# A two-of-eight mixture of experts over all tokens, rewritten as 23 one-expert tiles of 256 sorted token slots

### Which function is being tuned?

```python
def _moe(x, gW, gb, W1, b1, W2, b2):
    xf = x.reshape(-1, d)
    gates = jax.nn.softmax(xf @ gW + gb, axis=-1)
    top2_scores, top2_idx = jax.lax.top_k(gates, 2)
    w = (jax.nn.one_hot(top2_idx, NUM_EXPERTS, dtype=xf.dtype) * top2_scores[..., None]).sum(1)
    h = jax.nn.relu(jnp.einsum('nd,edf->enf', xf, W1) + b1[:, None, :])
    y = jnp.einsum('enf,efd->end', h, W2) + b2[:, None, :]
    out = jnp.einsum('ne,end->nd', w, y)
    return out.reshape(B, T, d)
attn_out = _attention(src, Wq, bq, Wk, bk, Wv, bv, Wo, bo)
x = _ln(src + attn_out, ln1_g, ln1_b)
ff = _moe(x, gW, gb, W1, b1, W2, b2)
return _ln(x + ff, ln2_g, ln2_b)
```

### Which lines change?

`experts_stage` goes and `sparse_stage` takes its place. All 8 experts' weights are loaded ahead, into SBUF. After norm and routing, each token's row (256 values, 8 weights and its row number) is stored twice by indirect DMA into `sorted_0`, one store for each of 16 token tiles and 2 choices. 23 tiles of 256 slots follow; each is loaded, transposed, split in high and low parts, and sent through the one expert that the tile belongs to, whose weights are split anew on ScalarE (high) and VectorE (low). ScalarE scales the result, and GpSimd adds it by indirect DMA to `sum_even` or `sum_odd` in HBM, which hold the residual and the biases' share at the start. Then both arrays are read back, added, and normed in four groups. The sorted list and the arrays are cleared by DMA during the attention ahead.

```diff
+ROUTED_0, TOP_0 = 8, 2
+TILES_0 = (SEQS * TOK * TOP_0 + ROUTED_0 * (SLOTS - 1)) // SLOTS
...
-def experts_stage(nc, sems, io, res, ident, eps, name, n_exp, n_routed, chunks, gated, acc, store, out=None):
+def sparse_stage(nc, sems, io, res, ident, eps, acc, all_up, all_dn, b_up, weights_in, weights_count):
...
+            for b in range(NX):
+                sp.wait_ge(base_added, b + 1)
+                there = sums[0][SLOTS + b * SLOTS:SLOTS + (b + 1) * SLOTS, :]
+                sp.dma_start(there.rearrange("(h p) d -> p h d", p=P), acc[:, H * b:H * (b + 1), :]).then_inc(base_out, 16)
+            sp.wait_ge(slots_out, 16 * SEQS * TOP_0)
+            for j in range(T):
+                after(sp, t_full, NX + j - RING + 1 if j >= RING else 0)
+                after(sp, w_slot_ready, j - RING + 1)
+                there = in_slots[j * SLOTS:(j + 1) * SLOTS, :].rearrange("(i p) d -> p i d", p=P)
+                sp.dma_start(xs[:, j % RING], there).then_inc(slot_in[j % RING], 16)
+            for n in range(2):
+                sp.wait_ge(added[n], 16 * H * ((T + 1 - n) // 2))
+            for g in range(GROUPS):
+                rows = slice(SLOTS + g * GT, SLOTS + (g + 1) * GT)
+                of = slice(g * TPG, (g + 1) * TPG)
+                for n, there in enumerate((x_src[:, of, 0:D], odd_sums[:, of, :])):
+                    sp.dma_start(there, sums[n][rows, :].rearrange("(h p) d -> p h d", p=P)).then_inc(sums_in[g], 16)
...
+            pool.wait_ge(consts_in, 16 * CONSTS)
+            scaled = lambda n, tiles: ln[:, n:n + 1, :].to_broadcast([P, tiles, D])
+            for x in range(NX):
+                rows = x_src[:, H * x:H * (x + 1), 0:D]
+                pool.wait_ge(xn_ready, x + 1)
+                pool.tensor_tensor(rows, rows, scaled(0, H), ALU.mult)
                 pool.drain()
+                pool.tensor_tensor(rows, rows, scaled(1, H), ALU.add).then_inc(x_ready, 1)
+            for g in range(GROUPS):
+                rows = res[:, g * TPG:(g + 1) * TPG, :]
+                last = pool.tensor_tensor(rows, rows, scaled(3, TPG), ALU.add)
+            last.then_inc(res_bias_added, 1)
+            pool.wait_ge(slots_ready, 1)
+            for t in range(SEQS):
+                for n in range(TOP_0):
+                    pool.indirect_dma_start(in_slots, bass.IndirectOffsetOnAxis(
+                        ap=slot[:, t * TOP_0 + n:t * TOP_0 + n + 1].bitcast(U32), axis=0), x_src[:, t, :],
+                        None).then_inc(slots_out, 16)
+            pool.wait_ge(base_out, 16 * NX)
+            for j in range(T):
+                pool.wait_ge(y_ready, j + 1)
+                after(pool, added[j % 2], 16 * H * (j // 2))
+                for i in range(H):
+                    pool.indirect_dma_start(sums[j % 2], bass.IndirectOffsetOnAxis(
+                        ap=to_row[:, j % 8, i:i + 1].bitcast(U32), axis=0), y[:, j % 3, i, :], None,
+                        compute_op=ALU.add).then_inc(added[j % 2], 16)
...
+            def up_weights(j):
+                numbers[j] = act.value_load(expert[0:1, j:j + 1], min_val=0, max_val=R - 1)
+                after(act, up_full, 2 * (j - 1))
+                act.activation(up_hi[:, j % 2], all_up[:, bass.ds(numbers[j], 1)].rearrange("p o k n -> p (o k) n"),
+                               ACT.Copy).then_inc(up_hi_ready, 1)
+            def down_weights(j):
+                after(act, dn_full, j - 1)
+                act.activation(dn_hi[:, j % 2], all_dn[:, bass.ds(numbers[j], 1)].rearrange("p o k n -> p (o k) n"),
+                               ACT.Copy).then_inc(dn_hi_ready, 1)
+            def hidden(j):
+                for f in range(NF):
+                    if f % 2 == 0:
+                        act.wait_ge(up_full, 2 * j + f // 2 + 1)
+                    if f == 0:
+                        after(act, h_lo_ready, j)
+                        after(act, dn_full, j - 1)
+                    src = up_ps[:, 2 * (j % 2) + f // 2, f % 2 * SLOTS:(f % 2 + 1) * SLOTS]
+                    bias = b_up[:, bass.ds(numbers[j], 1), f]
+                    act.activation(h[:, f, :], src, ACT.Relu, bias=bias)
+                    last = act.activation(h_hi[:, j % 2, f, :], src, ACT.Relu, bias=bias)
+                last.then_inc(h_hi_ready, 1)
+            def scale(j):
+                act.wait_ge(dn_full, j + 1)
+                act.wait_ge(w_slot_ready, j + 1)
+                after(act, added[(j - 3) % 2], 16 * H * ((j - 3) // 2 + 1) if j >= 3 else 0)
+                for i in range(H):
+                    last = act.activation(y[:, j % 3, i, :], dn_ps[:, j % 2, i * D:(i + 1) * D], ACT.Copy,
+                                          scale=w_slot[:, j % 4, i:i + 1])
+                last.then_inc(y_ready, 1)
+            up_weights(0)
+            up_weights(1)
+            high_part(NX)
+            for j in range(T + 1):
+                if j + 1 < T:
+                    high_part(NX + j + 1)
+                if j < T:
+                    down_weights(j)
+                    hidden(j)
+                if j + 2 < T:
+                    up_weights(j + 2)
+                if j:
+                    scale(j - 1)
...
+            for g in range(GROUPS):
+                of = slice(g * TPG, (g + 1) * TPG)
+                dve.wait_ge(sums_in[g], 32)
+                dve.tensor_tensor(acc[:, of, :], x_src[:, of, 0:D], odd_sums[:, of, :], ALU.add)
+                statistics(group_tiles(g), var2_ready)
+                if g:
+                    last_norm(g - 1)
+            last_norm(GROUPS - 1)
...
+            def up(j):
+                pe.wait_ge(x_lo_ready, NX + j + 1)
+                pe.wait_ge(up_lo_ready, j + 1)
+                after(pe, h_hi_ready, j - 1)
+                for f in range(NF):
+                    last = product(up_ps[:, 2 * (j % 2) + f // 2, f % 2 * SLOTS:(f % 2 + 1) * SLOTS], KD,
+                                   lambda kc, a: (up_hi, up_lo)[a][:, j % 2, kc, f * P:(f + 1) * P],
+                                   lambda kc, b: (x_hi, x_lo)[b][:, (NX + j) % 2, kc, :])
+                    if f % 2:
+                        last.then_inc(up_full, 1)
+            def down(j):
+                pe.wait_ge(h_lo_ready, j + 1)
+                pe.wait_ge(dn_lo_ready, j + 1)
+                after(pe, y_ready, j - 1)
+                for i in range(H):
+                    last = product(dn_ps[:, j % 2, i * D:(i + 1) * D], NF,
+                                   lambda f, a: (h_hi, h_lo)[a][:, j % 2, f, i * P:(i + 1) * P],
+                                   lambda f, b: (dn_hi, dn_lo)[b][:, j % 2, f, :])
+                last.then_inc(dn_full, 1)
+            for x in range(NX):
+                turn(x)
+                if x:
+                    route(x - 1)
+            route(NX - 1)
+            count()
+            biases()
+            turn(NX)
+            for j in range(T + 1):
+                if j + 1 < T:
+                    turn(NX + j + 1)
+                if j < T:
+                    up(j)
+                if j:
+                    down(j - 1)
...
+        def load_m0(sp):
+            sp.dma_start(m0_b_up[:], io["m0_b_up"]).then_inc(m0_in, 16)
+            for e in range(ROUTED_0):
+                sp.dma_start(m0_up[:, e], io["m0_up"][e]).then_inc(m0_in, 16)
+                sp.dma_start(m0_dn[:, e], io["m0_dn"][e]).then_inc(m0_in, 16)
+            for j in range(TILES_0):
+                sp.dma_start(io["sorted_0"][j * SLOTS:(j + 1) * SLOTS, :], io["empty_0"]).then_inc(m0_cleared, 16)
+            sp.dma_start(io["sum_even"][0:SLOTS, :], io["empty_0"][:, 0:D]).then_inc(m0_cleared, 16)
+            for j in range(1 + SEQS * TOK // SLOTS):
+                sp.dma_start(io["sum_odd"][j * SLOTS:(j + 1) * SLOTS, :], io["empty_0"][:, 0:D]).then_inc(m0_cleared, 16)
+            sp.wait_ge(m0_cleared, 16 * (TILES_0 + 2 + SEQS * TOK // SLOTS))
...
-            experts_stage(nc, sems, io, res, ident, eps, "m0_", 8, 8, 4, False, mixed, store["m0_"])
+            sparse_stage(nc, sems, io, res, ident, eps, mixed, m0_up, m0_dn, m0_b_up, m0_in, 16 * (1 + 2 * ROUTED_0))
```

More of the change, by code:

```diff
@@ L1389, in experts_stage @@
-def experts_stage(nc, sems, io, res, ident, eps, name, n_exp, n_routed, chunks, gated, acc, store, out=None):
-    k = Kit(nc, sems)
[L1397 to L1401, removed]
-    with k.mem:
[L1405 to L1494, removed]
@@ new lines, in sparse_stage, with x_free, slot_filled, group_tiles @@
+def sparse_stage(nc, sems, io, res, ident, eps, acc, all_up, all_dn, b_up, weights_in, weights_count):
+    k = Kit(nc, sems)
+    R, RING, H, NF, NX = ROUTED_0, 3, SLOTS // P, 4, SEQS * P // SLOTS
+    T, ROW_0 = TILES_0, D + ROUTED_0 + 1
+    in_slots = io["sorted_0"]
+    with k.mem:
+        x_at = -(-nc.sbuf_base // 32) * 32
+        x_src = k.sb("m0_x_src", [P, SEQS, ROW_0])
+        xs = k.sb("m0_xs", [P, RING, H, ROW_0])
+        x_hi = k.sb("m0_x_hi", [P, 2, KD, SLOTS], F32R)
+        x_lo = k.sb("m0_x_lo", [P, 2, KD, SLOTS], F32R)
```

(240 more changed lines are left out.)

405 lines of the change are left out of this document (106 added, 299 removed).

### What did one profiled run look like?

The page is one execution under the profiler, slowest core; times in us unless marked ns, Lnnn a source line. Parts: engine busy times, 40 slices in busy tenths (PEclk is TensorE's granted clock), DMA queues, the critical chain, the costliest instruction groups (busy, mean ns, idle before and its releaser), DMA issues. The chain is left out here.

```text
span 2150.0 us, 38080 instructions
## 1 busy us (share of the span) xinstructions
PE 1833.8 (85%) x13338; PEld 1578.2 (73%) x13338; DVE 1371.0 (64%) x2633; ACT 987.9 (46%) x1742; POOL 705.7 (33%) x554
## 2 busy tenths in 40 slices
PE   5999999849999998688769999998588864889994
PEld 4767777637888887577538999998466664889994
DVE  4778787746666654688763454446677657368883
ACT  3444444414433433466533444443355531258873
POOL 3354544463222220100070221110211103747775
PEclk9999999979999999799868999999799966989997
DMA  6010100000000000100010000000870001346666
GB/s 239 1 37 1 37 0 17 0 4 1 1 0 0 0 0 1 50 2 2 6 46 1 21 25 36 0 1 1 329 232 2 2 4 55 137 98 118 117 113 89
DMA packets 53855, 98.04 MB, mean 46 GB/s; under 512 B 9816, under 2 KB 40544, under 8 KB 52192
## 3 DMA queue, kind: packets, MB, share of 16 engines
q1 hardware_dynamic: 35696, 70.69, 10.4%
q0 software_dynamic: 18016, 25.47, 6.3%
HBM read 72.78 MB, written 41.22 MB: 53 GB/s over the span
## 5 line engine op out<-in xcount | busy, mean ns | idle before, releaser
L1614 ACT ACTIVATE m_h<-m_up_ps,m_b_use 128x512 f32<-128x512 f32 x128 | 88.4, 690 | 200.3 <-PE m_up_ps L1833 183.2
L1694 DVE TENSOR_TENSOR m_h_lo<-m_h,m_h_hi 128x512 fp32r<-128x512 f32 x128 | 111.8, 885 | 100.7 <-ACT m_h_hi L1615 100.6
L332 DVE SCALAR_TENSOR_TENSOR u<-xp_ps,conv_w,u 128x508 f32<-128x508 f32 (+2 forms) x192 | 142.6, 743 | 32.6 <-ACT u L254 13.3
L2386 PE MATMUL m_up_ps<-m_x_hi,m_up_hi 128*128 128x256 f32 x504 | 148.8, 295 | 11.4 <-DVE m_x_lo L2165 11.4
L1833 PE MATMUL m_dn_ps<-m_dn_hi,m_h_hi 128*128 128x256 f32 x512 | 146.0, 285 | 0.8 <-DVE mixed L1804 0.8
L1833 PE MATMUL m_dn_ps<-m_dn_hi,m_h_lo 128*128 128x256 f32 x512 | 145.8, 285 | 0.0
L1833 PE MATMUL m_dn_ps<-m_dn_lo,m_h_hi 128*128 128x256 f32 x512 | 144.7, 283 | 0.0
L2386 PE MATMUL m_up_ps<-m_x_hi,m_up_lo 128*128 128x256 f32 x504 | 144.2, 286 | 0.0
L2386 PE MATMUL m_up_ps<-m_x_lo,m_up_hi 128*128 128x256 f32 x504 | 144.2, 286 | 0.0
L211 POOL TENSOR_TENSOR u<-u,gate 128x512 f32<-128x512 f32 x64 | 80.6, 1280 | 193.0 <-DVE u L344 193.0
L678 POOL TENSOR_TENSOR a_qk<-a_qk,a_turned 128x512 f32<-128x512 f32 x64 | 82.7, 1292 | 153.6 <-DVE a_turned L755 153.3
(11 more groups left out here) (369 smaller groups left out, 5676.6 us busy)
## 6 DMA issues: line engine op xcount, KB each, us to landing
sorted<-in_empty SPq DMA_DIRECT2D x47, 273.0 KB, 15.2
m_xs<-sorted SPq DMA_DIRECT2D x47, 273.0 KB, 3.3
all_up<-in_m_up SPq DMA_DIRECT2D x16, 512.0 KB, 11.8
w_in<-in_w_in SPq DMA_DIRECT2D x4, 1024.0 KB, 7.2
w_up<-in_m_up SPq DMA_DIRECT2D x8, 512.0 KB, 3.6
w_dn<-in_m_dn SPq DMA_DIRECT2D x8, 512.0 KB, 4.3
all_dn<-in_m_dn SPq DMA_DIRECT2D x16, 256.0 KB, 11.8
a_w_qkv<-in_a_w_qkv SPq DMA_DIRECT2D x1, 3072.0 KB, 13.0
```

Of the source, the lines that this page charges most:

```text
L332: last = dve.scalar_tensor_tensor(acc[:, :, back:], xin[:, :, :TOK - back], w(TAPS - 1 - back), acc[:, :, back:], ALU.mult, ALU.add)
L1614: act.activation(h[:, f, :], up_ps[:, f, :], ACT.Relu, bias=b_use[:, par, f:f + 1])
L1694: dve.tensor_tensor(h_lo[:, g % 2, f, :], h[:, f, :], h_hi[:, g % 2, f, :].bitcast(F32), ALU.subtract).then_inc(h_ready, 1)
L2386: last = pe.matmul(to, still(c, a), moving(c, b), start=(c == 0 and a + b == 0), stop=(c == n - 1 and a == 1))
```

### How fast was the old version?

| what | value |
|---|---|
| time, median of 3 runs | 2153.22 us (2150.5 to 2154.48) |
| the profiled execution: its time, its span | 2151.77 us, 2150.0 us |
| PE busy, share of the span | 1833.8 us, 85% |
| DVE, ACT, POOL busy | 1371.0, 987.9, 705.7 us |
| last matmul of the attention in front of the changed stage | starts at 1066.82, runs 1.88 us |
| first `m_dn_ps` expert matmul (L1833), last one | 1147.0 us, 1497.6 us |
| first statistics of the next stage (`a_stats`, L1194) | 1510.14 us |
| one DVE pass of the norm over 128x256 (L1787) | median 479 ns |

### What happened to the run time?

Change in run time: -6.3%.

The kernel after takes 2017.22 us (median of 4 runs, 2010.73 to 2018.65) against 2152.06 us before (4 runs): the ratio is 0.9367, 95% interval 0.9344 to 0.9389. It is 135 us faster. The profiled execution has a span of 2014.7 us, against 2150.0 us before.

A forecast was written before the change was run, and what follows sets the result against it. ScalarE was taken to pace the tiles. 110 us to the tiles, 184 for the loop and 43 for the end sum to 337 us against 441, 104 less, or 2049 us; predicted 2050 us, range 2022 to 2086.

The forecast's parts named there:

- the pace of a tile: Tile loop: ScalarE paces at 7.8 us a tile, 7.3 us of work plus register loads; 23 tiles make 179 us.
- the loop with its filling: Tile loop: 23 tiles at ScalarE's pace make 179 us and filling 5, together 184 us.
- its 6.3 us: TensorE's time per tile: 24 up and 24 down matmuls 5.8 us, with transposes 6.3 us.
- Routing: Front of the changed stage, before the stores: norm to logits 41 us plus softmax, ranks and places 22, 63 us.
- Norm, transposes and logits: First part of routing, in series ahead of the tiles: about 41 us.
- softmax, ranks and places: Second part of routing, after the logits: about 22 us.
- The stores, landing and first load: Between routing and tiles: 32 stores at 1.27 us make 41, with landing and load 47 us, unhidden by a shared expert.
- The end: After the tiles: last additions landing 12, reload 4, last norm about 27, together 43 us.
- the additions to land and the first reload: Start of the end: last additions landing take 12 us, the reload 4.
- the last norm: End of the stage: norm no longer hidden, about 27 us, two passes at 0.48 us, statistics and a sum for 16 tiles.
- clearing and loading weights ahead: Beside the attention ahead: clearing and weights move there and were given no cost.
- The way to a slower kernel: Tile loop: clock stays at 0.50, tiles at 12.5 us make 288 us, kernel 2168 us; chance of slower 0.04.

The follow-up runs named there:

- the run where ScalarE waits for TensorE once per tile: Kernel after with ScalarE's copy making the high part of the up weights left out from the third tile on: 2014.88 us.

### Why was the prediction right in kind and wrong in size?

The direction held, and so did the main trade: less work on TensorE against work in series ahead and behind. Which engine paces the tiles did not hold. The main cause of the 135 us is the expert work taken off TensorE: 388 us from first to last expert matmul before, 148 us after. With 13 tiles in place of 23 the kernel took 1956.25 us, 61.0 us less than with all, so a tile of 256 slots costs 6.1 us and 23 cost some 140.

The step that failed is the pace of a tile. The prediction said that ScalarE paces the tiles, at 7.8 us, and gave 184 us to the loop with its filling; measured are 148.6 us, from the first transpose at 1184.74 to the end of the last scaling at 1333.37. This term alone is 35 us too large, and the whole forecast was 33 us too high. The forecast summed ScalarE's mean durations (1.06, 0.46 and 0.6 us) to 7.3 us and put 0.5 on top for register loads. But the records overlap: passes of 256 columns start 0.355 us apart, and a whole tile, register loads included, comes to 5.94 us from start to start. For TensorE the prediction did use the time of 24 matmuls in a chain and not the mean of one, and its 6.3 us was right to about 0.1 (measured 6.19); the error was to treat the two engines by different measures. With the ScalarE copy of the up weights left out (0.95 us a tile) the kernel took 2014.88 us, no real gain; with one of three down passes on TensorE left out (8 of a tile's 52 matmuls) it took 2014.78, and its loop was 5.9 us shorter in the trace; with both left out 1996.84, 20.4 us less. TensorE paces at 6.19 us and ScalarE stands 0.25 us behind it. With 6.3 us per tile and the same 5 us of filling the loop would have been 150 us, and the forecast 2015 us. That this lies so near 2017.22 is in part luck, as misses in the other terms nearly cancel.

On this the Trainium skill, page "ScalarE: Activation LUTs", section "What ACT_TABLE_LOAD costs", says that back-to-back ACTIVATEs overlap by about 93 ns. At the start of the loop the trace is near that: passes of 256 columns with a bias from SBUF are 0.47 us long and start 0.355 us apart, an overlap of about 0.11 us. Later in the loop the records are longer with the same distance of starts (0.74 us at 1211), and the overlap is larger than those 93 ns.

Routing, said to take 63 us, took 70.6 us, up to the first store at 1139.61. Two misses of opposite sign lie in it. Norm, transposes and logits, said to take 41 us, took 55.2 (to the first pass on the logits at 1124.21); softmax, ranks and places, said to take 22 us, took 15.4. The first miss is VectorE held up by GpSimd: 14 norm passes took 16.7 us beside GpSimd's scaling of the same rows and 4.61 us with that scaling cut to one column, and the kernel then took 2005.87 us, 11.4 us less. In that run the logits were ready 13.8 us sooner, after 41.4 us, which is about the 41 that were forecast. The forecast had no term for two engines working on the same rows at once. The Trainium skill, page "SBUF — State Buffer", section "Who interferes with whom", says that a VectorE pass in a two-port mode (it counts `tensor_scalar` among those that can be in one) and GpSimd share a pair of ports, and that whichever starts first holds it for its whole instruction while the other waits. The run agrees in that the delay goes with GpSimd's work; which mode the passes were in, no row shows.

The stores, landing and first load, said to take 47 us, took 45.1 (1139.61 to 1184.74). With 16 stores in place of 32 the kernel took 1995.09 us, 22.1 us less.

The end, said to take 43 us, took 38.7 from the last scaling on: 12.0 for the additions to land and the first reload (16 were said), and 26.7 for the last norm up to 1372.1 (27 were said). That clearing and loading weights ahead would cost nothing also held: 188 us of the attention ahead did the same work at a DMA share of 0.20 as at 0.01.

The way to a slower kernel, a clock that stays at 0.50 through the tiles, did not come about. Granted was 0.50 (1.2 GHz) from 1069 up to 1184 us, 0.72 on the mean from 1184 to 1200 and 1.00 (2.4 GHz) from 1200 to 1325: in the first tile matmuls of 256 columns start 0.21 us apart, from about 1193 us on 0.12. With TensorE the limit, and not 80% busy as forecast, the premise of that rival was gone as well. In the run with one down pass less, where ScalarE did pace and TensorE was busy 91.21 of 100 us, the granted clock was 1.00 too. Whether it would have stayed at 0.50 in a slower loop, no run shows.

In short, terms of 63, 47, 184 and 43 us became 70.6, 45.1, 148.6 and 38.7: 337 forecast, 303 measured.

### What carries over to other kernels?

To find what paces a loop, read each engine from start to start of the same instruction one turn later, for all engines alike; means of durations added up overstate ScalarE here by a quarter (7.3 against 5.94 us), and a view with no idle time and long records can hide slack. When work is cut by sending items to sorted tiles, price what then lies in series: here 240 us of matmuls went and 103 us of routing, stores, additions and norm came back, the stores alone at 1.27 us each. And where VectorE and GpSimd work on a long stretch of SBUF at once, check whether one of them slows the other before giving each its time alone: here 14 passes took 16.7 us in place of 4.61.

### What was not expected of the hardware?

In the loop ScalarE's records grew while their starts kept their distance: a pass of 256 columns is 0.47 us long at 1191 us and 0.74 us at 1211 us, with starts 0.355 us apart in both. In the run with less TensorE work, where ScalarE paces, a pair of scaling passes is shown as 2.04 us; in the run where ScalarE waits for TensorE once per tile it is 0.84. The records lengthen where ScalarE runs without slack and shorten where it has some. In the kernel after, the pass that writes `m_x_hi` (512 columns, one a tile) grows from 0.60 us at 1188 to 1.25 at 1237.50, while the turns are 5.94 us apart, and is back at 0.60 at 1268.39, with turns 6.19 apart; with less TensorE work it grows on to 2.00 us at 1283.35. What the longer part of a record stands for, no run shows; the tile's time followed the starts in every run. And the two limits are nearly equal in this loop, 6.19 and 5.94 us, so easing one alone took 2 us off the kernel's time, and both together 20 us.
